# Frame tiles of 128 rows with a buffer and queue of their own, and unread TensorE products in waits

## The diff under test

The frames of a group of 8 clips now form three tiles of 16 blocks by 8 clips (128, 128 and 120 rows), with the clip as the fastest index, and they are loaded in two halves of the 8 frames of a block. A step transposes one frame of the block for all clips with three transposes (four before). Group 0 has buffers of its own, in space that is used later, so that the frames of group 1 are asked for at once; all loads of frames are on SyncE's queue (two queues before, for group 0). The products of the embedding go frame by frame and each waits for its own split only, so group 0's second half and two of the four tap banks are transposed between the products of turn 0. Transposes of later groups come one turn later than before. Zeroing of the padding goes from VectorE to GpSimd. Waits for the small weights and the transposed b1 move to where they are used.

Products of the identity with itself, 128 by 128 in float32, whose result nobody reads (`keep_busy`), stand in the waits of the front (20, 5 and 4 of them) and at ten places of attention's end (44 in all); some of those have waits of later instructions pulled ahead of them.

```diff
-        xin = gflat[:, 0:GP * STRIDE * D].rearrange("p (a b) -> p a b", a=GP)
+        xin = gflat[:, 0:FT * STRIDE * D].rearrange("p (k n) -> p k n", k=FT)
+        FN = STRIDE * D
+        first_xin = [xn[:, 0:FN], xn[:, FN:2 * FN], hT[:, TOK - FN:TOK]]
...
+        def frames(queue, g, h):
+
+            landed = s_first[h] if isinstance(g, int) and g == 0 else s_xin[h]
+            clips = bass.ds(CLIPS * g, CLIPS)
+            cols = slice(h * HR * D, (h + 1) * HR * D)
+            whole = x[clips, 0:N * STRIDE, :].rearrange("b (m r) d -> m b (r d)", r=STRIDE)
+            for k in range(FT):
+                m0, m1 = k * MT, min((k + 1) * MT, N)
+                queue.dma_start(frame_tile(g, k)[0:(m1 - m0) * CLIPS, cols], whole[m0:m1, :, cols]).then_inc(landed, 16)
...
             nc_.dma_start(W_raw[:, :], tok_W).then_inc(s_wraw, 16)
-            sp.wait_ge(s_xzero, 1)
-
-            for p in range(0, GP, 2):
-                frames(sp, 0, p)
+            frames(sp, 0, 0)
+            sp.wait_ge(s_xzero, 2)
+            frames(sp, 0, 1)
+            for h in range(2):
+                frames(sp, 1, h)
...
-            for p in range(GP):
-                sp.wait_ge(s_xt, 2 * p + 2)
-                frames(sp, 1, p)
             for e in range(2):
                 weights(e, e)
             with sp.Fori(2, GROUPS) as g:
-                for p in range(GP):
-                    sp.wait_ge(s_xt, (g - 1) * XT_STEPS + 2 * p + 2)
-                    frames(sp, g, p)
+                for h in range(2):
+                    sp.wait_ge(s_xt, (g - 1) * XT_STEPS + HR * (h + 1))
+                    frames(sp, g, h)
...
+            def keep_busy(n, bank):
+
+                for _ in range(n):
+                    pe.matmul(ps[:, bank, 0:P], ident[:, :], ident[:, :], start=True, stop=True)
+
+            keep_busy(20, TOKEN_BANK)
             pe.wait_ge(s_wraw, 16)
...
-                for c in range(4):
-                    r = 4 * half + c
-                    mm = pe.transpose(ps[:, frame_bank(g, k), c * PM:(c + 1) * PM], xin[0:PM, p, r * D:(r + 1) * D],
-                                      ident[0:PM, 0:PM])
+                for c in range(FT):
+                    rows = tile_rows[c]
+                    mm = pe.transpose(ps[:, frame_bank(g, r), c * P:c * P + rows], frame_tile(g, c)[0:rows, r * D:(r + 1) * D],
+                                      ident[0:rows, 0:rows])
...
-                if f == 0:
-                    pe.wait_ge(s_xt_lo, (g + 1) * XT_STEPS)
-                    if g:
-                        pe.wait_ge(s_tok_out, g)
+                if f == 0 and g:
+                    pe.wait_ge(s_tok_out, g)
+                if s == 0:
+                    pe.wait_ge(s_xt_lo, g * XT_STEPS + r + 1)
...
-            for k in range(XT_STEPS):
-                transpose_frames(0, k)
-            pe.wait_ge(s_wt_lo, 4)
-            pe.wait_ge(s_centring, 2)
+            transpose_taps(W_ORDER[0])
+            transpose_taps(W_ORDER[1])
+            keep_busy(5, TOKEN_BANK)
+            transpose_frames(0, 0)
+            transpose_frames(0, 1)
+            keep_busy(4, TOKEN_BANK)
+            pe.wait_ge(s_wt_lo, 2)
...
             def unit(t, k):
 
-                g, k0 = embedded(t)
-                if g + 1 < GROUPS:
-                    transpose_frames(g + 1, k0 + k)
-                for f in range(2 * (k0 + k), 2 * (k0 + k) + 2):
-                    embed(g, f)
+                if t == 0:
+                    products(t, k)
+                    if k < 2:
+                        transpose_frames(0, 2 + k)
+                        transpose_taps(W_ORDER[2 + k])
+                    else:
+                        transpose_frames(0, 2 * k)
+                        transpose_frames(0, 2 * k + 1)
+                else:
+                    if t == 1 and k == 0:
+                        pe.wait_ge(s_wt_lo, 4)
+                    g, r0 = turned(t)
+                    if g < GROUPS:
+                        transpose_frames(g, r0 + k)
+                    products(t, k)
...
             second_variance(Z - 2)
+            pe.wait_ge(at_s["q"], QUADS - 2)
+            pe.wait_ge(at_s["res"], QUADS - 4)
+            keep_busy(6, 3)
             spread(Z, ln, LN_BANK, diag)
+            keep_busy(2, 3)
             weigh(QUADS - 4)
...
             first_up(3)
+            pe.wait_ge(at_s["res"], QUADS)
+            keep_busy(4, 3)
             second_spread(Z)
             first_up(4)
             logits(Z)
+            pe.wait_ge(gelu_done, 1)
+            keep_busy(7, 0)
             first_up(5)
             second_biases(0)
             combine(Z - 1)
             first_up(6)
+            keep_busy(6, 1)
             second_biases(4)
```

More of the change, by code:

```diff
@@ L37, in audio_tower @@
     rt_cols = [min(k * P, GN - P) for k in range(RT)]
+    CLIPS = 2 * GP
+    MT = P // CLIPS
+    FT = -(-M // MT)
+    HR = STRIDE // 2
+    tile_rows = [min(MT * CLIPS, CLIPS * M - k * MT * CLIPS) for k in range(FT)]
     assert D == P and TOK % P == 0 and H == 2 * P and E * 2 == P and PATCH == 2 * STRIDE
@@ L116, in audio_tower, with frame_tile @@
         cflat = cbuf[:, :, :].rearrange("p a b -> p (a b)")
-        xin = gflat[:, 0:GP * STRIDE * D].rearrange("p (a b) -> p a b", a=GP)
+        xin = gflat[:, 0:FT * STRIDE * D].rearrange("p (k n) -> p k n", k=FT)
+        FN = STRIDE * D
+        first_xin = [xn[:, 0:FN], xn[:, FN:2 * FN], hT[:, TOK - FN:TOK]]
+        assert FT == 3
+        def frame_tile(g, k):
+            return first_xin[k] if isinstance(g, int) and g == 0 else xin[:, k, :]
         XTN = STRIDE * GP * PM
-        xT_hi = parts_hi[:, 0:2 * XTN].rearrange("p (s r a m) -> p s r a m", s=2, r=STRIDE, a=GP)
-        xT_lo = parts_lo[:, 0:2 * XTN].rearrange("p (s r a m) -> p s r a m", s=2, r=STRIDE, a=GP)
+        xT_hi = parts_hi[:, 0:2 * XTN].rearrange("p (s r m) -> p s r m", s=2, r=STRIDE)
+        xT_lo = parts_lo[:, 0:2 * XTN].rearrange("p (s r m) -> p s r m", s=2, r=STRIDE)
         def weight_taps(in_x, in_w, c):
@@ L174, in flip_bank, with frame_bank @@
             return 6 + j if i >= EMBED_TURNS - 4 else j
-        def frame_bank(g, k):
-            return k % 4 if g == 0 else 6 + k % 2
+        W_ORDER = [0, 2, 1, 3]
+        W_BANKS = [6, 4, 7, 3]
+        def frame_bank(g, r):
+            return (0, 1, 2, 0)[r] if g == 0 and r < HR else 6 + r % 2
         GW = RT * E
@@ L200, in audio_tower @@
         s_xzero = sem("s_xzero")
-        s_xin = [sem(f"s_xin{p}") for p in range(GP)]
+        s_first = [sem(f"s_first{h}") for h in range(2)]
+        s_xin = [sem(f"s_xin{h}") for h in range(2)]
         s_xt = sem("s_xt")
@@ L256, in embedded, with turned @@
         def embedded(t):
-            return t // 2, t % 2 * 4
+            return t // 2, t % 2 * HR
+        def turned(t):
+            return (t + 1) // 2, (t + 1) % 2 * HR
         def first_norm(t):
@@ L283, in out_bank @@
             return 6 + b if b < 2 else b - 2
-        XT_STEPS = 2 * GP
+        XT_STEPS = STRIDE
         EX2 = E // 2 - 1
[L288 to L297, removed]
+        def frames(queue, g, h):
[6 more added lines that the diff above has]
+                queue.dma_start(frame_tile(g, k)[0:(m1 - m0) * CLIPS, cols], whole[m0:m1, :, cols]).then_inc(landed, 16)
+            at, left = (N - (FT - 1) * MT) * CLIPS, min(HR, T - N * STRIDE - h * HR)
+            rest = x[clips, N * STRIDE + h * HR:N * STRIDE + h * HR + left, :].rearrange("b r d -> b (r d)")
+            queue.dma_start(frame_tile(g, FT - 1)[at:at + CLIPS, h * HR * D:(h * HR + left) * D], rest).then_inc(landed, 16)
         @block.sync
@@ L410, in invert_halves @@
                                        ALU.mult).then_inc(l["diag"], 1)
+            for g in range(2):
+                pool.memset(frame_tile(g, FT - 1)[96:P, (T - N * STRIDE) * D:], 0.0).then_inc(s_xzero, 1)
+            pool.wait_ge(s_xzero, 2)
             pool.memset(q_st[:, :, :, :], 0.0).then_inc(at_s["zero"], 1)
@@ L519, in _, with transpose_taps, transpose_frames @@
             pe.wait_ge(s_ident, 2)
+            def keep_busy(n, bank):
+                for _ in range(n):
+                    pe.matmul(ps[:, bank, 0:P], ident[:, :], ident[:, :], start=True, stop=True)
+            keep_busy(20, TOKEN_BANK)
             pe.wait_ge(s_wraw, 16)
             Wv = W_raw[:, :].rearrange("e (d f) -> e f d", f=PATCH)
[L523 to L537, removed]
-                for c in range(4):
-                    r = 4 * half + c
-                    mm = pe.transpose(ps[:, frame_bank(g, k), c * PM:(c + 1) * PM], xin[0:PM, p, r * D:(r + 1) * D],
-                                      ident[0:PM, 0:PM])
+            def transpose_taps(c):
+                for f in range(4 * c, 4 * c + 4):
+                    mm = pe.transpose(ps[:, W_BANKS[c], f % 4 * P:(f % 4 + 1) * P], Wv[:, f, :], ident[:, :])
+                mm.then_inc(s_wt, 1)
+            def transpose_frames(g, r):
+                h, k = r // HR, g * XT_STEPS + r
```

(110 more changed lines are left out.)

## The computation

```python
# tokens: patches of 16 frames, stride 8, one product with W
tokens = jnp.einsum('bnpd,edp->bne', patches, Wr) + b
h = tokens
h = h + attention(layernorm(h))        # 8 heads of 16, inside each clip of 46 tokens
# feed-forward: router, top 42 of 64 experts, gates by softmax
probs = softmax(layernorm(h) @ router_w + router_b)
hid = gelu(einsum('td,edh->teh', xt, w1) + b1)    # xt = layernorm(h), hidden width 256
y = einsum('teh,ehd->ted', hid, w2) + b2
h = h + einsum('ted,te->td', y, comb)             # comb: gates, 0 for experts not chosen
```

## Where the time went without the edit

| quantity | value |
|---|---|
| measured, median of 3 | 1251.88 us |
| profiled execution, its own time | 1256.83 us |
| its span | 1255.0 us |
| TensorE (PE) busy | 1230.2 us, 98% |
| VectorE (DVE) busy | 1089.5 us, 87% |
| ScalarE (ACT) busy | 954.1 us, 76% |
| chain of waits: PE's share | 92% |
| mean granted clock of TensorE | 0.989 |

### Its profile

The page is one execution under the profiler, slowest core; times in us unless marked ns, Lnnn a source line. Parts: engine busy times, 40 slices in busy tenths (PEclk is TensorE's granted clock), DMA queues, the critical chain, the costliest instruction groups (busy, mean ns, idle before and its releaser), DMA issues.

```text
span 1255.0 us, 21788 instructions
## 1 busy us (share of the span) xinstructions
PE 1230.2 (98%) x6812; PEld 1038.7 (83%) x6812; DVE 1089.5 (87%) x1418; ACT 954.1 (76%) x1455; POOL 209.1 (17%) x264
## 2 busy tenths in 40 slices
PE   6999998999999999999999999999999999999998
PEld 6888886588888888888888888888888888888887
DVE  3457868799999999999999999999999999999997
ACT  3456656778888888888888888888888888888886
POOL 2345556101111111111111111111111111111110
PEclk8999999799999999999999999999999999999999
DMA  8222101333333333333333333333333333333321
GB/s 197 86 67 68 45 4 29 103 125 110 114 107 112 112 110 111 113 113 113 113 113 113 113 113 113 113 113 113 113 113 113 113 113 113 113 113 113 113 104 49
DMA packets 42816, 129.72 MB, mean 103 GB/s; under 512 B 4960, under 2 KB 30112, under 8 KB 34720
## 3 DMA queue, kind: packets, MB, share of 16 engines
q1 hardware_dynamic: 42532, 128.52, 30.9%
q10 hardware_dynamic: 252, 0.77, 0.3%
HBM read 127.01 MB, written 2.26 MB: 103 GB/s over the span
## 4 chain that ended last, share of the span: by engine, by line
PE 92%; DVE 3%; issue 1%; ACT 1%; POOL 1%; DMA 1%; SPq 0%; ACTq 0%; POOLq 0%
PE ps L796 13%; PE ps L818 13%; PE ps L797 13%; PE ps L816 13%; PE ps L795 13%; PE ps L817 13%; PE ps L540 1%; PE ps L556 1%; PE ps L558 1%; PE ps L557 1%; PE ps L653 1%; PE ps L809 1%; PE ps L641 1%; DMA gbuf<-in_x 1%; PE ps L564 1%
## 5 line engine op out<-in xcount | busy, mean ns | idle before, releaser
L1105 ACT ACTIVATE gbuf<-ps,b_col 128x512 f32<-128x512 f32 (+1 forms) x768 | 510.2, 665 | 191.1 <-PE ps L797 189.5
L1389 DVE TENSOR_TENSOR gbuf<-gbuf,cbuf 128x1024 f32<-128x1024 f32 (+1 forms) x384 | 453.8, 1183 | 78.6 <-ACT gbuf L1105 63.7
L1395 DVE TENSOR_TENSOR parts_lo<-gbuf,parts_hi 128x1024 fp32r<-128x1024 f32 (+1 forms) x384 | 475.7, 1240 | 0.6 <-ACT parts_hi L1129 0.4
L1113 ACT ACTIVATE parts_hi<-gbuf 128x896 fp32r<-128x896 f32 x376 | 381.9, 1016 | 0.2 <-DVE gbuf L1389 0.2
L795 PE MATMUL ps<-x_lo,w_hi 128*128 128x512 f32 (+1 forms) x768 | 294.2, 383 | 1.0 <-ACT gbuf L1105 1.0
L796 PE MATMUL ps<-x_hi,w_lo 128*128 128x512 f32 (+1 forms) x768 | 294.9, 384 | 0.0
L797 PE MATMUL ps<-x_hi,w_hi 128*128 128x512 f32 (+1 forms) x768 | 294.7, 384 | 0.0
L816 PE MATMUL ps<-parts_lo,w_hi 128*128 128x512 f32 (+1 forms) x768 | 293.3, 382 | 0.7 <-DVE parts_lo L1395 0.7
L818 PE MATMUL ps<-parts_hi,w_hi 128*128 128x512 f32 (+1 forms) x768 | 293.9, 383 | 0.0
L817 PE MATMUL ps<-parts_hi,w_lo 128*128 128x512 f32 (+1 forms) x768 | 292.8, 381 | 0.0
L795 PEld LDWEIGHTS ps<-x_lo,w_hi 128*128 128x128 f32 x768 | 144.8, 188 | 30.2 <-issue 3.6
(11 more groups left out here) (142 smaller groups left out, 849.2 us busy)
## 6 DMA issues: line engine op xcount, KB each, us to landing
cbuf<-comb_scratch SPq DMA_DIRECT2D x62, 1472.0 KB, 6.4
w_raw<-in_L_ffn_w SPq DMA_DIRECT2D x128, 128.0 KB, 5.9
gbuf<-in_x SPq DMA_DIRECT2D x30, 256.0 KB
gbuf<-in_x SPq DMA_DIRECT2D x30, 112.0 KB
cbuf<-comb_scratch SPq DMA_DIRECT2D x4, 512.0 KB, 4.7
out_y<-cbuf SPq DMA_DIRECT2D x5, 256.0 KB, 2.2
W_raw<-in_L_tok_W SPq DMA_DIRECT2D x1, 1024.0 KB, 5.5
cbuf<-comb_scratch SPq DMA_DIRECT2D x2, 448.0 KB, 4.3
```

The source lines that it names most:

```text
L1105: act.activation(gbuf[:, gs, s:s + m], ps[:, up_bank(n, t), 0:m], ACT.Gelu, bias=b1_col[:, b, :]).then_inc(gelu_done, 1)
L1113: act.activation(g_hi[:, gs, s:s + n], gbuf[:, gs, s:s + n], ACT.Copy).then_inc(hi_done, 1)
L1389: dve.tensor_tensor(gbuf[:, gs, s:s + n], gbuf[:, gs, s:s + n], cbuf[:, cs, s:s + n], ALU.mult).then_inc(mul_done, 1)
L1395: dve.tensor_tensor(g_lo[:, gs, s:s + n], gbuf[:, gs, s:s + n], g_hi[:, gs, s:s + n].bitcast(F32), ALU.subtract).then_inc(lo_done, 1)
```

## Timing with the edit

Change in run time: -0.61%.

The changed kernel takes 1245.60 us (median of 6 runs, 1245.19 to 1246.85) against 1252.11 us (median of 6 runs, 1250.96 to 1255.74): a ratio of 0.9939 with a 95% interval of 0.9921 to 0.9957, so 6.5 us or 0.6% faster. One thing has to be known of the kernel before to read its numbers: of 27 timed executions of it 17 took 1250.69 to 1252.70 us and 10 took 1255.09 to 1257.60 us, and the execution whose profile stands ahead of the prediction (1256.83 us) is of the second kind.

A forecast was written before the change was run, and what follows sets the result against it. It took the front as bound by what precedes the embedding's first product, then by a slow TensorE, and the turns and attention's end by TensorE. 6 + 2 + 4.5 = 12.5 us gave 1239 us, range 1231 to 1246 us.

The forecast's parts named there:

- Front: Before the embedding's first product: it should start near 12 us, about 6.5 us earlier; 6 us counted in case the clock falls.
- Turns: Frame transposes in the turns, where TensorE is the limit: three for four saves about 0.04 us in some 56 steps, 2 us.
- Attention's end: 225 to 240 us, TensorE busy at half clock: unread products holding the clock save 4 to 5 us, until VectorE limits.
- The way to a slower kernel: Clock falls in both places, 44 unread products cost 5 us, later transposes eat the front's gain: about 1256 us; slower 0.03.

## Looking back

### Why the direction was right and the size was not

The main cause of the measured 6.5 us is the new front. With the front alone, and nothing added at attention's end, the kernel took 1245.72 us against 1245.60 us for the whole change; with only the unread products of attention's end put into the kernel before it took 1252.24 us against 1251.78 us.

The forecast was 1239 us, 12.5 us less than the median of before, as a sum of 6 us in the front, 2 us in the turns and 4.5 us at attention's end. The measured time lies inside the forecast range of 1231 to 1246 us by 0.4 us only: the first term came true, the other two came to nothing in the median, and the width of the range covered them.

- **Front, forecast 6 us: right.** The step said that the first product of the embedding would start near 12 us, as it would only wait for the first half of the frames. It started at 11.80 us (12.13 and 12.71 us in two executions with the new front alone) instead of 18.49 to 18.88 us in three executions of the kernel before (19.99 us in one with only the end changed), and the first tokens were written at 25.71 us instead of 31.01 to 32.21 us, 5.3 to 6.5 us earlier. The forecast took off half a microsecond in case the clock fell while the loads were awaited. The unread products are what kept that loss away, and it would have been larger: without the front's 29 unread products the kernel took 1247.55 us, since its products started 0.31 us apart until 16.6 us. So the new front without them makes 4.2 us (1251.78 to 1247.55 us), or 4.7 us where both kernels have the unread products of the end (1252.24 to 1247.55 us), and the unread products make about 2 us. Which of its parts (three tiles for four, loads in halves, one queue, splits awaited one by one) makes how much of the 4.2 to 4.7 us was not run apart.
- **Turns, forecast 2 us: wrong.** The step took 0.04 us for each of 56 steps by letting three transposes of 128 rows replace four of 94. A step went only from 0.27 us (96.06 to 96.33 us on TensorE's timeline) to 0.25 us (88.50 to 88.75 us), so the saving was half of what the sum took. Two turns went from 23.64 us to 23.50 us. By an estimate from these numbers the saving is 56 times 0.02, or 1.1 us, and the four transposing steps that the change puts behind the first tokens cost 4 times 0.25, or 1.0 us, which the forecast had left out: from the first tokens to the last ones the profiled executions took 155.10 us before (32.21 to 187.31) and 155.01 us after (25.71 to 180.72).
- **Attention's end, forecast 4.5 us: wrong for the median.** The step read TensorE busy at half clock from 225 to 240 us and took it for the kernel's normal state. It was the state of one execution, 1256.83 us, while the sum was taken off a median of 1251.88 us in which it has no part. Two further executions of the unchanged kernel, 1251.62 and 1250.69 us, ran that stretch at a clock of 1.00 and needed 48.4 us from the end of the turns to the first down-projection, where the profiled one needed 53.3 us. There the unread products have nothing to give: with them the same stretch takes 48.8 us. What they do is to take away the executions over 1255 us, which were 10 of 27 of the kernel before; with them it was none of 6 of the changed kernel, none of 10 with them alone in the kernel before, and none of 10 with them and the new front without its own unread products. Whether the products do this or the three waits that were pulled ahead with them was not run apart, and only one execution over 1255 us has a profile. Of 7 executions with the new front alone one took 1249.49 us, with a fall in its profile, and six took 1245.31 to 1246.28 us. The other half of the step held: TensorE at full clock is not the limit there. In the execution of 1250.69 us it was busy for 4.13 of 5 us from 225 to 230 us, with VectorE at 4.45 and ScalarE at 4.93.
- **The way to a slower kernel** that was named put 44 unread products on the path at 0.08 us each. Each shows as two records, and six of them (186.59 to 188.01 us) took 0.24 us each, so about 10 us in all. Between the end of the turns and the first down-projection they cost 0.3 to 0.5 us all the same, because nearly all of them lie in waits: in about the last 34 us before the first down-projection TensorE was busy for 33.76 us in the changed kernel and for 27.56 us in the execution of 1250.69 us of the kernel before, VectorE for 29.90 and 30.11 us. The priced unit was a third of the true one, and the place decided.

What decides in which execution of the kernel before the clock falls stays open. How busy TensorE was just before does not tell the executions apart: from 220 to 225 us it was busy for 3.40 of 5 us in the execution in which the clock fell, and for 3.65 and 3.85 us in those in which it did not; with the new front alone it was busy for 2.87 of 5 us from 205 to 210 us in an execution in which it fell and for 2.88 us in one in which it did not. The Trainium skill says, in "TensorE: Matmul & The Clock Gate", section "What's actually happening", that the slow level is the default, that activity releases it, and that the count of slow products differs between runs of the same kernel. That runs differ is what these executions show: the kernel before kept the clock at 1.00 at attention's end twice and lost it once, and the kernel with the new front alone kept it once and lost it once.

### What to carry to other kernels

Before a profile is used for a sum, set its execution's own time beside the median: here it was 4.95 us above it, and attention's end, where the clock fell to 0.50, was 4.9 us longer than in the two executions near the median, so the 4.5 us taken from it were not in the median. Unread products in waits are then an insurance against such executions and cost little where another engine sets the pace: 0.3 to 0.5 us in their stretch for some 10 us of TensorE's time, and at most 0.9 us of the whole time (1252.24 us with them alone, 1251.34 us as the median of those executions of the kernel before that stayed under 1253 us). In a front that waits for loads, an order that starts on the first half that has landed was worth 4.2 to 4.7 us as a whole, and keeping TensorE working while the loads come another 2 us.

### What the runs showed that was not expected

The granted clock can read 1.00 while TensorE works at little more than half its pace. In the unchanged kernel's execution of 1250.69 us the view by stretches gives 1.00 for 18 to 22 us:

```profile
18.00:22.00 4.00, 4.00 (x18) 3.92 (x19) 0.69 (x2) 0.97 (x2) 0.00 (x0) 1.00 0.98 225
```

but its products of 368 columns start 0.31 us apart there, and 0.17 us apart only from 21.7 us on:

```profile
18.95 0.51 PE L557 MATMUL ps<-parts_hi,x_lo 128*128 128x368 f32 x1
19.25 0.51 PE L558 MATMUL ps<-parts_hi,x_hi 128*128 128x368 f32 x1
19.56 0.51 PE L556 MATMUL ps<-parts_lo,x_hi 128*128 128x368 f32 x1
...
21.69 0.33 PE L558 MATMUL ps<-parts_hi,x_hi 128*128 128x368 f32 x1
21.86 0.33 PE L556 MATMUL ps<-parts_lo,x_hi 128*128 128x368 f32 x1
```

The execution of 1251.62 us shows a clock of 0.50 for the same stretch and nearly the same number of products. The Trainium skill warns in "TensorE: Matmul & The Clock Gate", section "Seeing it yourself", that the trace's events of the clock gate have been seen to be unreliable; this trace agrees, so the spacing of equal products is the surer reading.

Writing the tokens of a group from PSUM became faster with the new order of clips and blocks: ScalarE took 0.89 us for 128x368 before (0.88 to 0.92 us over the eight groups) and 0.55 us after (0.55 to 0.57 us), for the same number of elements. In this instruction the change made the order different in which PSUM is read and the tokens are written; neither was run apart.

```profile
187.31 0.89 ACT L973 ACTIVATE hT<-ps,bias_cols 128x368 f32<-128x368 f32 x1
```

```profile
180.72 0.55 ACT L1043 ACTIVATE hT<-ps,bias_cols 128x368 f32<-128x368 f32 x1
```
